# Three zero-filled tables that are their own predicates, an earlier softplus, and a later bias on x

### Which function is being tuned?

```python
x = x + gnn(layernorm(x), (src, dst), edge_type, ...)     # x: 384 x 1024
x = x + ffn(layernorm(x), ...)
# gnn: q, k, v = x @ w.T + b, then inner projections q2, k2, v2, 16 heads of 64
w = softplus(edge_type_weights)                            # 4 types
mask = full((384, 384), -inf)
mask = mask.at[src, dst].set(w[edge_type - 1])             # 12288 edges, the last one stays
mask[i, i] = where(isneginf(mask[i, i]), w[3], mask[i, i])
attn = softmax(q2 @ k2.T / 8 + mask)
out = (attn @ v2) @ wo.T + bo
```

### What was edited?

The tables become three, filled with zeros, so that a scattered value, never zero, is its own predicate for the copy. The background (-1e30, and the edge weight w[3] on the diagonal) is built in the mask beforehand. The softplus moves ahead of the layernorm, the edge values from VectorE to GpSimd, and the bias DMAs behind the masking of the first head.

```diff
-TABLES = 4
+TABLES = 3
+LEAST = 1e-37
...
-                sp.dma_start(table_nat[:, t], mask8[:]).then_inc(table_in, 16)
+                sp.dma_start(table_nat[:, t], zeros[:]).then_inc(table_in, 16)
...
+            pool.wait_ge(w8_ready, 2)
+            pool.tensor_scalar(evalue[:], place_of[:], 0.0, w8[:, 0:1], ALU.is_equal, ALU.mult).then_inc(values, 1)
+            for n in range(1, 4):
+                pool.tensor_scalar(epart[:], place_of[:], float(n), w8[:, n:n + 1], ALU.is_equal, ALU.mult).then_inc(values, 1)
+                pool.wait_ge(values, 2 * n)
+                pool.tensor_tensor(evalue[:], evalue[:], epart[:], ALU.add).then_inc(values, 1)
+                pool.wait_ge(values, 2 * n + 1)
+            pool.memset(mask8[:], -ABSENT).then_inc(absent_set, 1)
             pool.wait_ge(table_in, 16 * TABLES)
...
-            pool.dma_start(mask8[:, 0], table_nat[:, 0, 0]).then_inc(mask_in[0], 16)
-            pool.dma_start(over[:, :, 0], table_nat[:, 1:3, 0]).then_inc(mask_in[0], 16)
-            pool.dma_start(over_last[:, 0], table_nat[:, 3, 0]).then_inc(mask_in[0], 16)
-            pool.dma_start(mask8[:, 1:NT], table_nat[:, 0, 1:NT]).then_inc(mask_in[1], 16)
-            for t in range(1, TABLES):
+            pool.dma_start(over[:, :, 0], table_nat[:, 0:2, 0]).then_inc(mask_in[0], 16)
+            pool.dma_start(over_last[:, 0], table_nat[:, 2, 0]).then_inc(mask_in[0], 16)
+            for t in range(TABLES):
                 pool.dma_start(over_of(t)[:, 1:NT], table_nat[:, t, 1:NT]).then_inc(mask_in[1], 16)
-
+            pool.wait_ge(masked, NT)
             pool.wait_ge(normed, 4)
...
+            act.dma_start(spx[:, 0], etw.partition_broadcast(P)).then_inc(etw_in, 16)
+            act.dma_start(types_i[:], edge_types).then_inc(types_in, 16)
+            act.wait_ge(spx_ready, 2)
+            nc.scalar.activation(spx[:, 2], spx[:, 1], ACT.Exp).then_inc(sp_act, 1)
             act.dma_start(turns_i[:], edge_turns).then_inc(turns_in, 16)
-            act.dma_start(types_i[:], edge_types).then_inc(types_in, 16)
-            act.dma_start(spx[:, 0], etw.partition_broadcast(P)).then_inc(etw_in, 16)
+            act.wait_ge(sp_act, 1)
+            nc.scalar.activation(spx[:, 3], spx[:, 2], ACT.Ln, bias=1.0).then_inc(sp_act, 1)
...
             variance(0, 0)
-            inverse(0, 0, range(5))
+            dve.wait_ge(sp_act, 2)
+
+            nc.vector.scalar_tensor_tensor(out=w8[:], in0=spx[:, 0], scalar=0.0, in1=spx[:, 3],
+                                           op0=ALU.max, op1=ALU.add).then_inc(w8_ready, 1)
+            inverse(0, 0, (0,))
+            dve.wait_ge(w8_ready, 1)
+
+            nc.vector.tensor_scalar(w8[:], w8[:], 8.0, LEAST, ALU.mult, ALU.max).then_inc(w8_ready, 1)
+            inverse(0, 0, range(1, 5))
...
-                for t in range(TABLES - 1):
-                    nc.vector.tensor_scalar(present[:, t], over_of(t + 1)[:, s], -0.5 * ABSENT, None, ALU.is_gt).then_inc(found, 1)
-                for t in range(TABLES - 1):
-                    dve.wait_ge(found, (TABLES - 1) * s + t + 1)
-                    if t:
-                        dve.wait_ge(laid, (TABLES - 1) * s + t)
-                    nc.vector.copy_predicated(mask8[:, s], present[:, t], over_of(t + 1)[:, s]).then_inc(laid, 1)
-                dve.wait_ge(laid, (TABLES - 1) * (s + 1))
-                cells_own = mask8[:, s, s * P:(s + 1) * P]
-                nc.vector.scalar_tensor_tensor(out=bare[:], in0=cells_own, scalar=-0.5 * ABSENT, in1=ident[:],
-                                               op0=ALU.is_le, op1=ALU.mult).then_inc(bare_found, 1)
-                dve.wait_ge(bare_found, s + 1)
-                nc.vector.copy_predicated(cells_own, bare[:], own[:]).then_inc(owned, 1)
-                dve.wait_ge(owned, s + 1)
+                for t in range(TABLES):
+                    if t or s:
+                        dve.wait_ge(laid, TABLES * s + t)
+                    nc.vector.copy_predicated(mask8[:, s], over_of(t)[:, s].bitcast(I32), over_of(t)[:, s]).then_inc(laid, 1)
+                dve.wait_ge(laid, TABLES * (s + 1))
+
+            dve.wait_ge(absent_set, 1)
+            nc.vector.tensor_scalar(corner[:], ident[:], 1.0, ABSENT, ALU.subtract, ALU.mult).then_inc(corner_ready, 1)
+            dve.wait_ge(corner_ready, 1)
+            for s in range(NT):
+                nc.vector.scalar_tensor_tensor(out=mask8[:, s, s * P:(s + 1) * P], in0=ident[:], scalar=w8[:, 3:4],
+                                               in1=corner[:], op0=ALU.mult, op1=ALU.add).then_inc(diagonal, 1)
+            dve.wait_ge(diagonal, NT)
+            dve.wait_ge(mask_in[0], 32)
             lay_over(0)
```

More of the change, by code:

```diff
@@ L112, in gnn_ffn @@
         ones = place("ones", [P, 1], F32, 4)
-        own = place("own", [P, P], F32, 4)
+        corner = place("corner", [P, P], F32, 4)
         inexact = place("inexact", [P, FFN_UNITS], F32, 4)
@@ L122, in gnn_ffn @@
         codes = place("codes", [P, ETILES * TURNS], F32, 4)
+        epart = place("epart", [P, ETILES], F32, 4)
         later = place("later", [P, TURNS, 32], BF16, 2)
@@ L141, in gnn_ffn @@
         base = place("base", [P, ETILES], F32, 4)
-        is_type = place("is_type", [P, 4, ETILES], F32, 4)
         assert at[0] <= keys_end, at[0]
@@ L160, in gnn_ffn @@
         over_last = place("over_last", [P, NT, NODES], F32, 4)
-        present = place("present", [P, TABLES - 1, NODES], I32, 4)
-        bare = place("bare", [P, P], I32, 4)
         assert at[0] <= nc.sbuf_usable_end, at[0]
+        at[0] = keys_end
+        zeros = place("zeros", [P, NT, NODES], F32, 4)
         at[0] = shared + NT * FEAT * 4
@@ L224, in gnn_ffn @@
         later_set = sem("later_set")
[L225 to L228, removed]
+        diagonal = sem("diagonal")
+        corner_ready = sem("corner_ready")
+        absent_set = sem("absent_set")
         laid = sem("laid")
@@ L290, in over_of @@
         def over_of(t):
-            return over[:, t - 1] if t < 3 else over_last[:]
+            return over[:, t] if t < 2 else over_last[:]
         block = ctx.enter_context(nc.Block())
@@ L378, in _ @@
             pool.memset(ones[:], 1.0).then_inc(consts, 1)
-            pool.memset(mask8[:], -ABSENT).then_inc(consts, 1)
+            pool.memset(zeros[:], 0.0).then_inc(consts, 1)
             pool.memset(later[:], 0.0).then_inc(consts, 1)
@@ L399, in _ @@
             pool.wait_ge(later_set, 2 * TURNS)
[L400 to L403, removed]
             pool.wait_ge(types_in, 16)
             pool.tensor_copy(types[:], types_i[:]).then_inc(e_ready, 1)
-            pool.wait_ge(e_ready, 5)
-            pool.tensor_tensor(codes[:], codes[:], turns[:, 1], ALU.add).then_inc(e_ready, 1)
+            pool.wait_ge(e_ready, 3)
             pool.tensor_scalar(place_of[:], types[:], 0.0, 4.0, ALU.is_equal, ALU.mult).then_inc(e_ready, 1)
@@ L410, in _ @@
             pool.tensor_scalar(base[:], base[:], float(CELLS), None, ALU.mult).then_inc(e_ready, 1)
-            pool.wait_ge(e_ready, 9)
+            pool.wait_ge(e_ready, 6)
             pool.tensor_tensor(place_of[:], place_of[:], evalue[:], ALU.add).then_inc(e_ready, 1)
             pool.tensor_tensor(base[:], base[:], spare[:], ALU.subtract).then_inc(e_ready, 1)
+            pool.wait_ge(turns_in, 16)
+            pool.tensor_copy(turns[:], turns_i[:]).then_inc(e_ready, 1)
+            pool.wait_ge(e_ready, 9)
+            pool.tensor_scalar(codes[:], turns[:, 0], float(NODES), None, ALU.mult).then_inc(e_ready, 1)
+            pool.wait_ge(e_ready, 10)
+            pool.tensor_tensor(codes[:], codes[:], turns[:, 1], ALU.add).then_inc(e_ready, 1)
             pool.wait_ge(e_ready, 11)
             pool.tensor_tensor(eshift[:], codes[:, 0:ETILES * TURNS:TURNS], base[:], ALU.add).then_inc(e_ready, 1)
-            for n in range(4):
-                pool.tensor_scalar(is_type[:, n], place_of[:], float(n), None, ALU.is_equal).then_inc(e_ready, 1)
-            pool.wait_ge(values, 4)
+            pool.wait_ge(w8_ready, 2)
[6 more added lines that the diff above has]
+            pool.memset(mask8[:], -ABSENT).then_inc(absent_set, 1)
             pool.wait_ge(table_in, 16 * TABLES)
@@ L510, in _ @@
             turned_hi(0)
[L511 to L514, removed]
             split_hi(2, 2, 1)
@@ L533, in _ @@
                     split_ahead(i + 2, uu)
+                if i == 0:
+                    act.wait_ge(table_in, 16 * TABLES)
                 for s in range(NT):
@@ L724, in turned_lo @@
                                             ALU.subtract).then_inc(act_lo, 1)
+            dve.wait_ge(etw_in, 16)
+            nc.vector.tensor_scalar(spx[:, 1], spx[:, 0], -1.0, None, ALU.mult).then_inc(spx_ready, 1)
+            dve.wait_ge(spx_ready, 1)
+            nc.vector.tensor_tensor(spx[:, 1], spx[:, 1], spx[:, 0], ALU.min).then_inc(spx_ready, 1)
             dve.wait_ge(x_sem[0], 16)
@@ L753, in _ @@
             first_split_lo(0)
```

(21 more changed lines are left out.)

### What did one profiled run look like?

One profiled execution on the slowest core, in us unless ns is written; L12 is line 12 of the kernel. 1 busy time (PEld: TensorE's weight loads), 2 busy tenths in 40 slices (PEclk: granted clock), 3 DMA queues, 4 the chain that ended last, 5 costly groups with the idle time before them and its releaser, 6 DMA issues.

```text
span 393.4 us, 6154 instructions
## 1 busy us (share of the span) xinstructions
PE 356.5 (91%) x1934; PEld 328.3 (83%) x1934; DVE 294.4 (75%) x814; ACT 207.7 (53%) x366; POOL 197.2 (50%) x176
## 2 busy tenths in 40 slices
PE   5799999999999999802999999999988998999896
PEld 5699988899999999702998998988976886898774
DVE  3998888867767765448587876876967698777737
ACT  2873434244333344301588877887875653764540
POOL 8336777777777777720232442343341100999200
PEclk9699999999999999955899999999999999899899
DMA  6965546334334335696032323314418342250004
GB/s 243 406 188 153 154 120 203 114 107 146 123 114 152 113 116 161 181 276 123 6 123 76 94 86 116 95 55 115 125 55 320 105 165 106 86 182 3 0 2 160
DMA packets 19484, 51.77 MB, mean 132 GB/s; under 512 B 5312, under 2 KB 6928, under 8 KB 19456
## 3 DMA queue, kind: packets, MB, share of 16 engines
q1 hardware_dynamic: 14832, 46.98, 36.6%
q0 software_dynamic: 4192, 3.99, 4.8%
q10 hardware_dynamic: 432, 0.44, 0.3%
HBM read 44.27 MB, written 3.98 MB: 123 GB/s over the span
## 4 chain that ended last, share of the span: by engine, by line
PE 29%; DMA 21%; DVE 18%; issue 12%; POOL 12%; ACT 6%; DVEq 1%; SPq 0%; ACTq 0%; POOLq 0%
DMA table<-evalue,cell 16%; POOL table L428 11%; PE bank L1300 9%; PE bank L1099 6%; DVE prob L870 4%; PE bank L1189 3%; PE bank L1085 3%; PE bank L1335 3%; DMA over_last<-table 3%; DMA stage<-in_weights 2%; PE bank L1166 2%; PE bank L1179 2%; ACT q L559 1%; ACT prob L565 1%; DVE k_lo L850 1%
## 5 line engine op out<-in xcount | busy, mean ns | idle before, releaser
L428 POOL DMA_INDIRECT table<-evalue,cell x96 | 104.3, 1087 | 41.9 <-issue 24.1
L447 POOL TENSOR_TENSOR w_lo<-stage,w_hi 128x1024 fp32r<-128x1024 f32 x14 | 33.5, 2394 | 81.1 <-ACT w_hi L477 81.1
L477 ACT ACTIVATE w_hi<-stage 128x1024 fp32r<-128x1024 f32 x56 | 59.0, 1055 | 19.3 <-PE bank L1099 17.8
L1085 PE MATMUL bank<-xt_hi,w_hi 128*128 128x384 f32 x184 | 61.5, 334 | 0.0
L1085 PE MATMUL bank<-xt_hi,w_lo 128*128 128x384 f32 x184 | 61.5, 334 | 0.0
L1085 PE MATMUL bank<-xt_lo,w_hi 128*128 128x384 f32 x184 | 61.5, 334 | 0.0
L672 DVE TENSOR_TENSOR w_lo<-stage,w_hi 128x1024 fp32r<-128x1024 f32 x39 | 46.5, 1194 | 4.9 <-ACT w_hi L477 4.9
L521 ACT ACTIVATE qk_hi<-bank,col 128x384 f32 (+1 forms) x24 | 13.9, 581 | 58.8 <-PE bank L1085 58.8
L565 ACT ACTIVATE prob<-prob,negmax 128x384 f32<-128x384 f32 x48 | 29.3, 611 | 29.1 <-DVE negmax L870 28.9
L1085 PE MATMUL bank<-qk_hi,w_lo 128*128 128x384 f32 x128 | 44.2, 346 | 0.0
L1085 PE MATMUL bank<-qk_hi,w_hi 128*128 128x384 f32 x128 | 44.2, 345 | 0.0
(11 more groups left out here) (158 smaller groups left out, 888.0 us busy)
## 6 DMA issues: line engine op xcount, KB each, us to landing
stage<-in_weights SPq DMA_DIRECT2D x64, 512.0 KB, 3.5
stage_b<-in_weights SPq DMA_DIRECT2D x8, 512.0 KB, 5.1
table<-mask SPq DMA_DIRECT2D x4, 576.0 KB, 12.1
xs<-in_x SPq DMA_DIRECT2D x3, 512.0 KB, 5.7
table<-evalue,cell POOLq DMA_INDIRECT x96, 3.0
k_hi<-k_hi SPq DMA_DIRECT2D x8, 192.0 KB, 4.3
k_lo<-k_lo SPq DMA_DIRECT2D x8, 192.0 KB, 4.3
xs<-in_bo POOLq DMA_DIRECT2D x3, 512.0 KB, 14.1
```

Source lines behind the costliest of these rows:

```text
L428: pool.indirect_dma_start(out=table, out_offset=bass.IndirectOffsetOnAxis(ap=cell[:, t:t + 1], axis=0), in_=evalue[:, t:t + 1], in_offset= ...
L447: pool.tensor_tensor(w_lo[:, slot], stage[:, slot], f32(w_hi[:, slot]), ALU.subtract).then_inc(lo_ready, 1)
L477: nc.scalar.activation(w_hi[:, slot], stage[:, slot], ACT.Copy).then_inc(hi_ready, 1)
L1085: last = nc.tensor.matmul(dst[:, 0:NODES], wp[:, slot, w], ap[:, a0 + k], start=n == 0, stop=n == last_n)
```

### How long did it take before?

| what | value |
|---|---|
| median of 3 runs | 394.5 us (394.38 to 395.68) |
| profiled execution | 395.12 us, span 393.4 us |
| PE, DVE, ACT, POOL busy | 356.5, 294.4, 207.7, 197.2 us |
| chain that ended last, by engine | PE 29%, DMA 21%, DVE 18%, issue 12%, POOL 12% |
| PE busy in 160 to 165 us | 5.00 us, granted clock 1.00 |
| PE busy in 165 to 185 us | 0.34, 0.00, 0.98 and 1.01 us in the four stretches of 5 us |
| granted clock in 165 to 190 us | 0.89, 0.50, 0.50, 0.50, 0.56 |
| DMA share in 165 to 185 us | 0.90, 1.03, 1.08, 0.59 |

### What did the forecast say?

TensorE was taken to bound most of the kernel, but the scatter, read-back and laying-over chain its standstill from 165 to 186 us. Terms -7.4 - 1 + 5.5 + 0.5 = -2.4 us gave 392.1, lowered to 391.5 us, range 386.5 to 396.

### Did it help?

About level: a run takes 0.31% less time than it did.

The changed kernel took 394.44 us (median of 20 runs, 392.16 to 395.94) against 395.15 us before (median of 20 runs, 393.88 to 396.84); the ratio is 0.9969, with a 95% interval of 0.9956 to 0.9983. That is 0.3%, or about 1.2 us, faster; the two medians differ by 0.7 us. The profiled execution took 392.51 us, with a span of 390.8 us against 393.4 us before. It is one of the quicker runs of the changed kernel, so a comparison of the two traces shows more gain than the typical run has.

A forecast was written before the change was run, and what follows sets the result against it.

The forecast's parts named there:

- The first scatter starts perhaps 1 us earlier.: At the start: edge values leave VectorE's path, so the first scatter, at 25.0 us before, comes perhaps 1 us earlier.
- The wait for the softplus and its table loads: At the start: the layernorm waits for the softplus and its table loads, about 1 us.
- Four against three in flight: 5.5 us.: In the scatters: a ring of three leaves 4.2 us, less about 0.4 us, per landing; longer landings cost 5.5 us.
- the long landings from 25 to 40 us: In the early scatters: landings with a median of 4.7 us don't fit a ring of three, costing 4 us.
- The correction on top: In the scatters: landings may get shorter with fewer in flight, so 391.5 us is predicted instead of 392.1 us.
- Behind the scatters: 7.4 us less.: From first read to last masked tile: 22.7 us becomes 7 + 3 x 2.75 = 15.3 us, 7.4 us less.
- The laying over and masking of a tile: On VectorE behind the read-back: three copies and a mask take some 2.75 us per tile, against about 4.1 us before.
- The reads: Table read-back: with fewer table bytes and no bias on the DMA engines, first tile after 7 us, others when wanted.
- The bias transfers beside the attention, 0.5 us.: After the masking: bias transfers, moved beside the attention's weights, may cost 0.5 us.
- The sum of the prediction, -2.4 us: Whole kernel: -7.4 behind the scatters, -1 at the start, +5.5 for the ring, +0.5 for the bias.

### Why was the prediction wrong?

The prediction was 391.5 us, 3.0 us or 0.8% under the 394.5 us it started from; the kernel took 394.44 us. It is faster, but by 0.3% (1.2 us), and the time lies in the range of 386.5 to 396 us.

**The main cause of the outcome.** The zero-filled tables and the later bias take 9.4 us out of the stretch from the first read of the tables to the last masked tile (22.7 to 13.3 us in the profiled executions), but the last scatter, which that stretch waits for, comes 6.9 us later (159.25 to 166.19 us). Of this, 2.0 us is the late start and 4.1 us the shallower ring; the other 0.8 us stays when four are in flight again. With a fourth table for the scatters alone, not read back, the kernel took 392.46 us (0.8% under the kernel before); with the start of before alone it took 393.2 us (0.7% under); with both it took 390.04 us (1.5% under, 5.8 us). So late start and shallow ring take away 4.5 of the 5.8 us that the rest of the change gives.

**"The first scatter starts perhaps 1 us earlier."** This step failed. It started 2.0 us later (26.98 against 25.00 us), a miss of 3 us. The wait for the softplus and its table loads was put at about 1 us. It is 2.9 us: the edge weights land only at 6.5 us, and behind them stand Exp, a table load of 1.28 us, Ln and a second table load of 1.28 us before ScalarE can take the first square root, at 10.10 instead of 7.17 us. TensorE's projections and the first edge tiles move with it. That the first scatter moved by 2.0 us only fits the edge values having come off VectorE's path, which wasn't run by itself. With the old start put back the first scatter was at 25.08 us again, and the time 0.35% or 1.4 us shorter. The Trainium skill, page "ScalarE activation tables: per-element evaluation and per-set limits", section "What a function is on this engine", gives 1283 ns for a switch between functions of different sets; the 1.28 us of each load agree.

**Four against three in flight: 5.5 us.** The size was near: the scatters from the fourth to the last took 132.9 us, and 128.8 us with four in flight again, 4.1 us less. The working was not what happened. 4 of the 5.5 us were counted for the long landings from 25 to 40 us, but with three and with four in flight the 24th scatter started at the same time (61.48 and 61.59 us). 2.9 us were lost from there to the 32nd, by 75 us, and about 1.2 us around 120 to 126 us. That the sum came near is in part luck, as the place of the loss changes too: in a kernel that had the start of before and three in flight, 3.8 us were already lost at the 24th scatter and 9.7 us at the last, against the one with the same start and four in flight. The correction on top, that landings might get shorter with fewer in flight (391.5 instead of 392.1 us), had nothing in a row behind it and was not seen: the median landing was 2.9 us with three in flight and the old start, against 3.0 us in the kernel before.

**Behind the scatters: 7.4 us less.** It was 9.4 us. The laying over and masking of a tile was sized well: 2.6 us for each of the last two against the 2.75 us forecast. The reads were misjudged in cause as well as in size. The first tile was there after 4.2 us instead of 7 us, and all tiles after 8.1 us where it had been 14.3 us; the gain was put down to the bias transfers and the fourth table. With the bias transfers put back behind the reads the stretch grew by only 0.7 us. With a fourth table to read, the reads took 2.1 us longer. The largest part is a collision that the prediction did not see: the last weight load and the key copies before the standstill. In the kernel before they went out from 162.3 us, together with the first read. With three tables and reads that start together with them, at 165 us, the reads take 11.8 us, but 8.0 us once the load and copies are held back. So of the 14.3 us before, 8.0 us is the reading of three tables, 3.8 us the load and copies and 2.1 us the fourth table; this leaves 0.4 us to the bias, as the reads of four tables took 13.9 us with the bias late. The changed kernel's reads start at 169 us, behind the load and the copies, and so its late scatters hide most of their own price: in the profiled executions, with the ring of four put back, scatters that were done 4.1 us earlier brought the last masked tile only 0.2 us forward (2 us between the typical runs), and a further 3.5 us came when the load was held (388.63 us). The Trainium skill, page "DMA: Bandwidth & Descriptors", section "Issuing engines are not separate DMA queues", says that transfers issued by any engine run on the same 16 DMA engines and interleave; that reads issued by GpSimd got slower beside a load issued by SyncE agrees with it.

**The bias transfers beside the attention, 0.5 us.** Nothing of it shows: from the last masked tile to the end it is 208.3 us against 208.5 us.

**Trace against typical run.** The sum of the prediction, -2.4 us, is what the two traces show up to the last masked tile, but that is luck: a miss of 3 us at the start is made up by 2 us behind the scatters, 0.6 us in the ring and 0.5 us at the bias. The typical run gains less, because the profiled execution (392.51 us) was a quick one among runs of 392.16 to 395.94 us. The typical run is 1.9 us longer, and no trace shows in which step. In the eight profiled executions, one of each kernel tried here, the part behind the last masked tile took 207.9 to 209.2 us, while their times went from 388.4 to 396.6 us, so the difference is likely to lie ahead of it. The scatters with three in flight are a candidate: from the fourth to the last they took 132.9 us in the changed kernel's profiled execution and 137.9 us in that of the kernel with the start put back, which was the longest of its runs. That they make the slower half of the runs wasn't shown.

### What carries over to other kernels?

A stretch that waits for a serial chain of small DMAs is shortened only if the chain still ends as early: before removing a buffer, compare the longest landings, not the median, with the time that the remaining ones give, and don't trust the sum to better than a few us, as where and how much is lost changes with the start. When a transfer on the critical path moves, look at what else is issued at its new time; here 4 us gained in the scatters gave 0.2 us in the traces and 2 us in the typical run until a weight load that nobody waited for was moved out of the way. Work that is put ahead of the first stage costs the arrival of its own input and its table loads, however small it is.

### What did the runs show of the hardware?

Landings of the same indirect DMA differ by more than a factor of two within one execution: 2.2 to 5.3 us, with a median of 3.0 us, in the kernel before. The gap on GpSimd between two of them was 0.30 us at the least, whether the trace names a landing or nothing for it. Beyond this gap, waits for landings came to 5.9, 7.4 and 10.8 us in three executions with three in flight, and to 0.1 to 0.7 us in those with four. A read-back of three tables took 8.0 us alone and 11.8 us beside a load of 512 KB and two key copies that the profile gives as 192 KB each. In the kernel with the load held, the load's delay cost nothing that shows: the last tile was masked 3.6 us earlier and the time fell by 3.5 us. Exp, Ln and a square root in this order had a table load of 1.28 us between each two.
